# Axial attention on one core: the image loop of TensorE's and the vector engine's programs written out

**Profile.** How to read it: one execution, slowest core, us unless ns; L and a number is a source line. 1 busy time by engine, 2 the same in 40 slices (tenths; PEclk the granted TensorE clock), 3 DMA queues, 4 the chain that set the end, 5 groups by cost and what they waited for, 6 DMA issues and landing times.

```text
span 2881.3 us, 61925 instructions
## 1 busy us (share of the span) xinstructions
PE 2622.9 (91%) x21504; PEld 2394.8 (83%) x21504; DVE 1458.0 (51%) x2443; ACT 807.7 (28%) x1921; POOL 533.3 (19%) x609
## 2 busy tenths in 40 slices
PE   8998999989999899988999999998899989999863
PEld 7997999869998799977989788997899879998642
DVE  2226444564446544465444744448344574446762
ACT  1225222342223322243222422225222242223410
POOL 0001121121212211121111211112112221121330
PEclk9999999999999999999999999999999999999986
DMA  6550799869998699986999769997799868996899
GB/s 215 162 162 29 262 330 323 276 229 308 316 325 278 208 331 321 324 273 228 327 326 315 250 228 320 323 323 249 255 314 324 303 235 285 323 323 230 316 385 386
DMA packets 284163, 809.77 MB, mean 281 GB/s; under 512 B 20992, under 2 KB 21632, under 8 KB 283904
## 3 DMA queue, kind: packets, MB, share of 16 engines
q1 hardware_dynamic: 148736, 537.66, 51.4%
q10 hardware_dynamic: 135168, 268.45, 30.1%
HBM read 537.59 MB, written 268.44 MB: 280 GB/s over the span
## 4 chain that ended last, share of the span: by engine, by line
PE 42%; DMA 24%; issue 22%; DVE 5%; POOL 2%; ACT 1%; SPq 1%; POOLq 0%; DVEq 0%; ACTq 0%
PE psum L395 26%; DMA out<-x 17%; PE psum L380 8%; DMA x<-x 6%; DVE x L713 3%; PE psum L416 2%; POOL pr L321 1%; PE psum L450 1%; PE psum L505 1%; DMA out<-QK 1%; POOL s_hl L297 1%; PE psum L486 1%; PE psum L443 1%; SPq L212 1%; PE psum L406 1%
## 5 line engine op out<-in xcount | busy, mean ns | idle before, releaser
L395 PE MATMUL psum<-wqkv,x 128*128 128x192 f32 x8192 | 1433.6, 331 | 38.0 <-issue 24.3
L395 PEld LDWEIGHTS psum<-wqkv,x 128*128 128x128 f32 x8192 | 1361.4, 192 | 69.8 <-issue 39.1
L713 DVE SCALAR_TENSOR_TENSOR x<-psum,bias_o,x 128x1024 f32<-128x1024 f32 x480 | 615.6, 1284 | 308.5 <-DMA x<-x 168.0
L741 DVE TENSOR_TENSOR QK<-psum,bias_qkv 128x256 f32 (+1 forms) x512 | 217.1, 424 | 792.5 <-PE psum L395 792.2
L380 PE MATMUL psum<-s_hl,wo_hi 128*128 128x512 f32 (+1 forms) x1024 | 472.1, 461 | 131.1 <-DVE x L713 103.0
L598 ACT ACTIVATE pt<-psum 128x128 f32<-128x128 f32 x512 | 141.8, 277 | 1236.9 <-DVE QK L741 1235.5
L380 PE MATMUL psum<-s_hl,wo_lo 128*128 128x512 f32 (+1 forms) x1024 | 417.1, 407 | 0.0
L380 PEld LDWEIGHTS psum<-s_hl,wo_hi 128*128 128x128 f32 x1024 | 200.9, 196 | 198.7 <-DVE x L713 125.2
L276 POOL TENSOR_TENSOR pr<-pr,rs 128x256 f32<-128x256 f32 x128 | 78.5, 613 | 1364.4 <-DVE rs L725 1364.4
L297 POOL TENSOR_TENSOR s_hl<-S_late,s_hl (+1 forms) x182 | 231.6, 1273 | 288.7 <-ACT s_hl L576 244.6
L380 PEld LDWEIGHTS psum<-s_hl,wo_lo 128*128 128x128 f32 x1024 | 201.9, 197 | 24.2
(11 more groups left out here) (40 smaller groups left out, 1741.9 us busy)
## 6 DMA issues: line engine op xcount, KB each, us to landing
x<-x ACTq DMA_DIRECT2D x256, 1024.0 KB, 7.7
x<-x SPq DMA_DIRECT2D x480, 512.0 KB, 6.3
out<-x SPq DMA_DIRECT2D x480, 512.0 KB, 7.0
QK<-x SPq DMA_DIRECT2D x32, 512.0 KB, 9.2
out<-QK SPq DMA_DIRECT2D x32, 512.0 KB, 9.4
wqkv<-wqkv_t SPq DMA_DIRECT2D x1, 384.0 KB, 6.1
V<-wo_t SPq DMA_DIRECT2D x2, 128.0 KB, 8.7
bias_qkv<-qkv_b SPq DMA_DIRECT2D x1, 64.0 KB, 6.9
```

What stands on the lines that cost most here:

```text
L395: last = nc.tensor.matmul(bank[p % 2][:, r * 3 * D:(r + 1) * 3 * D], x1[slot][:, k, at:at + W], wqkv[:, k, :], start=(k == 0), stop=(k == ...
L713: nc.vector.scalar_tensor_tensor(out=x_in, in0=ps.rearrange("p a n -> p (a n)"), scalar=bias_o[:, o:o + 1], in1=x_in, op0=ALU.add, op1=ALU ...
L741: nc.vector.tensor_tensor(QK[:, :, bass.ds(s * ROWS + 2 * p, 2), :], bank[p % 2][:, 0:6 * D].rearrange("p (r q d) -> p q r d", r=2, q=3)[: ...
```

**Timings so far.**

- time, median of three: 2885.77 us
- the profiled execution: own time, span: 2883.44 us, 2881.3 us
- TensorE matmul busy: 2622.9 us (91%), mean granted clock 0.972
- vector engine busy: 1458.0 us (51%)
- ScalarE, GpSimd busy: 807.7 us (28%), 533.3 us (19%)
- moved by DMA: 809.77 MB, mean 281 GB/s
- instruction queues of the DMA (q8, q14): 188 packets, 3.08 MB; 71 packets, 0.58 MB

**Computes.**

```python
qkv = einsum('bchw,oc->bohw', x, qkv_w) + qkv_b        # 512 -> 3 * 64 channels
q, k, v = split(qkv, 3, axis=1)
attn_h = softmax(einsum('bqhw,bkhw->bwqk', q, k), -1)  # one 64x64 matrix per column w
out_h  = einsum('bwqk,bkhw->bqhw', attn_h, v)
attn_v = softmax(einsum('bqhw,bkhw->bhqk', q, k), -1)  # one 64x64 matrix per row h
out_v  = einsum('bhqk,bkhw->bqhw', attn_v, v)
out = einsum('bchw,oc->bohw', gamma * (out_h + out_v), out_w) + out_b + x
```

**Change tried.** TensorE's and the vector engine's loops over images 1 to 7 become Python loops: the program holds each image's instructions one after the other, with constants in place of the register index. Three groups of registers in which TensorE counted the values of its waits become constants too. Loops inside an image stay, as do the image loops of ScalarE, GpSimd and SyncE, and TensorE's loop behind the last image.

```diff
-            bd_due = pe.alloc_register("bd_due")
-            pt_due = [pe.alloc_register(f"pt_due{k}") for k in range(2)]
-            s_due = [pe.alloc_register(f"s_due{k}") for k in range(2)]
-            for due in (bd_due, *pt_due, *s_due):
-                pe.reg_mov(due, 1)
...
                 pe.wait_ge(v_norm, t + 2)
-                pe.reg_add(bd_due, bd_due, 2)
...
-                pe.wait_ge(bd_ready, bd_due)
+                pe.wait_ge(bd_ready, 2 * (t + 1) + 1)
...
                         for k in range(2):
-                            pe.wait_ge(s_added[k], s_due[k])
+                            pe.wait_ge(s_added[k], b * TURNS + 1)
...
-                pe.reg_add(pt_due[k], pt_due[k], 3)
...
-            def apply_cols(i, k):
-
-                pe.wait_ge(pt_ready[k], pt_due[k])
-                pe.wait_ge(s_added[k], s_due[k])
-                pe.reg_add(s_due[k], s_due[k], 1)
+            def apply_cols(b, i, k):
+
+                pe.wait_ge(pt_ready[k], 3 * (b * TURNS + i + 1) + 1)
+                pe.wait_ge(s_added[k], b * TURNS + i + 1)
...
             image(0, False)
-            with pe.Fori(1, B) as b:
+            for b in range(1, B):
                 image(b, True)
...
             image(0, False)
-            with dve.Fori(1, B) as b:
+            for b in range(1, B):
                 image(b, True)
```

More of the change, by code:

```diff
@@ L529, in middle @@
                     probs_t(b, i, 1)
-                    apply_cols(i, 0)
+                    apply_cols(b, i, 0)
                     if more:
@@ L534, in middle @@
                         project(b - 1, EARLY + s, o)
-                    apply_cols(i, 1)
+                    apply_cols(b, i, 1)
             def image(b, second):
```

**Effect.** The edit saved 1.5% of the run time.

The changed kernel takes 2843.75 us (median of four runs, 2831.55 to 2847.68) against 2886.23 us before (median of four runs); the ratio is 0.9846, with a 95% interval of 0.9814 to 0.9878. The profiled execution took 2847.68 us, its span is 2845.5 us, 35.8 us shorter than the span before, and its mean granted clock is 0.975.

A forecast was written before the change was run, and what follows sets the result against it. Between images, TensorE was taken as what the other engines wait for. Gaps of 24.3 us plus 10 us of slow clock gave 34 us off 2886 us; predicted 2853 us, 8 in 10 within 2838 to 2874.

The forecast's parts named there:

- Six gaps, 24.3 us, are the branch back: TensorE idles between images, before the first projection, branching to its program's head: six gaps, 24.3 us, removed by unrolling.
- The slow clock behind each gap, 6 x 1.7 = 10 us: After each gap TensorE's first sixteen matmuls take 4.4 us instead of 2.6; without gaps 10 us goes too.
- The vector engine must start every image before TensorE can go on, so unrolling both takes away both: At image heads, the vector engine's six memset gaps, 20.0 us, coincide with TensorE's; unrolling both loops removes both.
- Little is given back: Just after the gap transfers are idle, DMA share 0.07 then 0.00, so little of the 34 us should return.
- ScalarE's and GpSimd's own branches stay hidden: Both keep their image-loop branches; ScalarE is first needed about 5 us after its last work, enough for a branch as long.
- The strongest way to the other side, longer programs that stall on their fetches: Fetching seven times the program stalls TensorE some 7 us per image or moves the gap: about 2895 us; slower: 0.06.
- Registers, at most a few us: Removed register additions in the unrolled programs are worth at most a few us, not counted in the sum.

**Why the prediction was right.**

The main cause: TensorE's return to the head of its image loop left it idle for 3.0 to 4.8 us six times, 24.3 us, and each time it then ran at 1.2 GHz for a while (granted clock 0.50 in the 2 us behind each of the six), 11.2 us more. Writing out its loop removes both, 35.5 us of the 35.8 us by which the profiled spans differ. With TensorE's loop alone written out the kernel took 2848.34 us, as good as the whole change at 2843.75.

- **Six gaps, 24.3 us, are the branch back.** Right. They are gone in the changed kernel, while with the vector engine's loop alone written out the time was 2884.2 us (ratio 0.9986, interval 0.9963 to 1.0008) and the six gaps stood at 23.5 us. With a loop of one pass for each image, so that a branch instruction and the counting registers stay but nothing is gone back to, there is no gap and the time is 2847.87 us. In the trace of the kernel before, TensorE's compare-and-branch took 3.4 to 5.2 us the six times it went back and 0.08 us when it left the loop. The return itself is what costs, and it brings fetches: three packets of 16 KB more for each return, on average, on TensorE's instruction queue. The Trainium skill says why in "Runtime: NRT & Kernel Launch", section "Instruction fetch mechanics": instructions are fetched ahead in sequence, and a taken branch to a page that isn't held has to fetch it first. The packets and the gaps here agree: each of the twelve returns of the two kernels that keep TensorE's loop ended 1.4 to 1.9 us after the last packet that had landed during it. That TensorE waited for those very packets is inferred from this; nothing held a packet back to test it.
- **The slow clock behind each gap, 6 x 1.7 = 10 us.** Right; measured 11.2 us, 1.4 to 2.9 us a gap. The granted clock in the first 2 us behind the gap of image 2 was 0.50, and in the changed kernel it is 1.00 at the same place. Why it comes behind these gaps is what "TensorE: Matmul & The Clock Gate" of the Trainium skill tells in the section "HAM oscillation": idle stretches of TensorE put its clock back to the lower level. When TensorE was held up by a plain wait of 4.6 us, with no branch, its first step took 12.5 to 13.7 us in place of 10.67 too.
- **"The vector engine must start every image before TensorE can go on, so unrolling both takes away both."** This step was wrong, though it cost the sum nothing. The vector engine's gaps of 2.5 to 4.4 us were hardly in the way: TensorE does 5.4 us of projections at the head of an image before it needs anything from that engine. With them left in and TensorE's loop written out, TensorE waited for 0.92 and 0.35 us in two images of six and not at all in the others.
- **Little is given back.** Right. From the start of image 1 to the start of image 7 only 2.3 us of difference are left beside the gaps and slow steps. With gaps put back by extra clears that TensorE waits for, 41.4 us of gap and slow clock made the profiled span 40.1 us longer; by the medians the time rose by 33 us.
- **ScalarE's and GpSimd's own branches stay hidden.** Right. In the changed kernel the trace has ScalarE's next register instruction 2.6 to 3.8 us after each of its five branches back, at least 1.6 us before its first work of the image, which comes 0.03 us after the vector engine's addition on which it waits ends (at image 2, 629.70 + 0.42, then 630.15). GpSimd's way back takes 0.2 us, so there was nothing to hide.
- **The strongest way to the other side, longer programs that stall on their fetches.** It did not happen: the longer program moved less, 170 packets against 188, since a loop fetches its body again at each pass in any case, and then some.
- **Registers, at most a few us.** Not distinguishable: with the branch and the counting registers in place 2847.87 us against 2843.75, with intervals that overlap for most of their length. The arithmetic on the loop index was not put back alone; in the profiled pair 2.3 us are left for it and everything else from image 1 to image 7.

The forecast of 33 us less against 42.5 us by the medians was low by 9 us. One microsecond of it is the clock term, and one the rounding of a sum of 34. Another 6.7 us is where the two profiled executions lie among their runs, 2.8 us below one median and 3.9 us above the other; it belongs to no term, and the spread of single runs, 16 us, is larger.

**What to carry to other kernels.**

A long loop body on the engine that sets the pace can cost far more than a branch instruction at each return: look in the waits view for an "issue" gap at the first instruction of the body, multiply by the returns, and add what the slow clock behind it takes from the same matmuls. Write out that engine's loop alone first; engines that have several microseconds to spare at the head of the body can keep theirs. Fetch traffic is no argument against it where the loop fetches its body again at each pass anyway, as this one did.

**What the runs showed of the hardware.**

A return over a whole image's program took TensorE 3.0 to 4.8 us of idle time in the kernel before, and the vector engine 2.7 to 4.1 us there and 2.5 to 4.4 us with TensorE's loop alone written out. It isn't the same for every engine: GpSimd's next register instruction came 0.2 us after each of its six branches back over an image. TensorE's loop behind the last image, whose body is 16 matmuls, took 0.21 to 0.24 us for each branch back. A compare-and-branch that falls through took 0.07 to 0.09 us and left no idle time ahead of the next matmul. "Advanced Engine Details and Errata" of the Trainium skill, section "Control Flow Timing", gives about 51 ns for an unconditional branch and 108 ns for a compare-and-branch; the compare-and-branches here that fell through took somewhat less than the second figure, and TensorE's six returns over an image, at 3.4 to 5.2 us, some 31 to 48 times as much. No trace here has a record of an unconditional branch. The loops inside an image on the vector engine return too, and show no such gap: beside the 20.0 us at the clear, its idle time put to "issue" in the kernel before comes in pieces of 0.3 us at most, and after every branch back of these loops the next register instruction follows within 0.28 us. What sets the cheap returns apart from the dear ones, the length of the body for one, was not varied.
